# Project products of the attention stages: four 128x32 column tiles in place of the whole array

## The diff under test

The project job calls `product_of`, which is `in_strips` while attention runs, in place of `whole_product`. `in_strips` cuts the 128 columns of the weights, which are the 128 output partitions, into four tiles of 32, and issues one matmul for each, all four with the same moving data. The calls, the accumulation and the place of the results in PSUM stay. A job has 16 products in place of 4.

```diff
                 elif kind == "project":
                     taken("hidden", i, CHUNKS - 1)
                     for m in range(CHUNKS * j, CHUNKS * (j + 1)):
                         n, chunk = m // CHUNKS, m % CHUNKS
-                        last = whole_product(to[:, 128 * n:128 * (n + 1)], 128, tiles.hidden[:, chunk, 128 * n:128 * (n + 1)],
+                        last = product_of(to[:, 128 * n:128 * (n + 1)], 128, tiles.hidden[:, chunk, 128 * n:128 * (n + 1)],
                                          w_project[:, chunk, :], chunk == 0, chunk == CHUNKS - 1)
```

## The computation

```python
x = x + conv(group_norm(x))
t = to_tokens(x)
def attn_block(x):                       # x = layer norm of t
    q = qz_ring(heads(x) + rx_theta)     # 16 heads of 8
    ctx = softmax(q @ q.T / sqrt(8)) @ q
    x1 = ln(x + ctx @ w_comb.T + b_comb)
    zf = cos(x1[..., :8]) * cos(ry_theta)
    h = relu(zf @ w1.T + b1)             # 512 hidden units: job "hidden"
    ffn_out = h @ w2.T + b2              # job "project"
    return ln(x1 + ffn_out)
t = t + attn_block(ln(t))
t = t + top2_of_8_experts(ln(t))
```

## The kernel as it stood

| what | value |
|---|---|
| time, median of 3 | 611.22 us |
| the profiled execution's own time | 610.77 us |
| its span (slowest core) | 609.0 us |
| mean granted TensorE clock of the cores | 0.986 to 0.994 |
| TensorE matmuls busy | 555.9 us, 91% |
| TensorE weight loads busy | 195.1 us, 32% |
| ScalarE busy | 506.6 us, 83% |
| VectorE busy | 423.8 us, 70% |
| exponentials of the attention | 512, 482.7 us busy |
| sums of the attention | 2048 records, 267.5 us busy |
| project products in attention, `w_project,hidden` | 192 records, 26.7 us busy, 286 ns mean |
| their weight loads | 192 records, 22.9 us busy, 191 ns mean |
| the chain of waits, by engine | TensorE 51%, ScalarE 25%, VectorE 19% |

### Profiler output for the unedited kernel

The page is one execution under the profiler, slowest core; times in us unless marked ns, Lnnn a source line. Parts: engine busy times, 40 slices in busy tenths (PEclk is TensorE's granted clock), DMA queues, the critical chain, the costliest instruction groups (busy, mean ns, idle before and its releaser), DMA issues.

```text
span 609.0 us, 12061 instructions; the slowest of 8 cores (604.4 to 609.0 us)
## 1 busy us (share of the span) xinstructions
PE 555.9 (91%) x4834; PEld 195.1 (32%) x4834; DVE 423.8 (70%) x1125; ACT 506.6 (83%) x595; POOL 182.1 (30%) x228
## 2 busy tenths in 40 slices
PE   5997899899989999999988999999889888988897
PEld 1441232223222333323222332223234121422675
DVE  6596766787965877767765778566645687576874
ACT  0029998989999988999999889999987998878733
POOL 4000001215125123136845042148602405043120
PEclk7999999999999999999999999999999999989998
DMA  6010000103410000042120000330210000000020
GB/s 185 2 34 2 1 2 3 34 1 101 147 71 2 2 1 1 1 128 82 44 57 6 2 1 1 91 120 22 67 18 1 2 1 1 1 2 1 2 52 19
DMA packets 23432, 19.92 MB, mean 33 GB/s; under 512 B 14240, under 2 KB 15976, under 8 KB 23376
## 3 DMA queue, kind: packets, MB, share of 16 engines
q1 hardware_dynamic: 21088, 18.23, 10.3%
q10 hardware_dynamic: 2288, 0.92, 0.7%
HBM read 10.68 MB, written 8.39 MB: 31 GB/s over the span
## 4 chain that ended last, share of the span: by engine, by line
PE 51%; ACT 25%; DVE 19%; POOL 2%; issue 2%; DMA 1%; DVEq 0%; POOLq 0%; ACTq 0%
ACT probs L1054 24%; PE sums_acc L788 19%; PE scores L767 7%; PE bank L803 6%; PE bank L692 6%; PE bank L808 4%; PE scores L677 2%; PE scores L803 2%; DVE block_stats L1326 1%; DVE hidden L1664 1%; POOL rstd L1092 1%; DMA sums<-in_conv_w 1%; PE scores L799 1%; DVE context L1558 1%; PE sums_acc L692 1%
## 5 line engine op out<-in xcount | busy, mean ns | idle before, releaser
L1054 ACT ACTIVATE probs<-scores 128x1024 f32<-128x1024 f32 x512 | 482.7, 1052 | 64.7 <-PE scores L767 62.2
L788 PE MATMUL sums_acc<-probs,values 128*32 128x512 f32 x2048 | 267.5, 605 | 1.9 <-DVE sums L1549 1.6
L767 PE MATMUL scores<-keys_queries 32*128 32x512 f16 x1024 | 101.2, 385 | 24.3 <-ACT probs L1054 21.8
L1090 POOL TENSOR_TENSOR variance<-token_stats,eps 128x4 f32<-128x4 f32 (+1 forms) x35 | 10.5, 300 | 252.9 <-DVE token_stats L1329 252.8
L767 PEld LDWEIGHTS scores<-keys_queries 32*128 32x128 f16 x1024 | 25.8, 91 | 148.5 <-ACT probs L1054 110.1
L788 PEld LDWEIGHTS sums_acc<-probs,values 128*32 128x32 f32 x2048 | 43.4, 108 | 71.2 <-issue 63.9
L1128 POOL TENSOR_TENSOR hidden<-hidden 128x512 f32<-128x512 f32 x22 | 28.4, 1290 | 70.0 <-DVE x L1657 43.3
L692 PE MATMUL bank<-padded,w_conv 128*128 128x512 f16 x189 | 47.3, 393 | 1.5 <-DVE padded L1320 1.5
L1664 DVE TENSOR_TENSOR hidden<-bank,gates_unscaled 128x512 f32<-128x512 f32 x44 | 30.2, 686 | 21.7 <-PE bank L808 21.6
L808 PE MATMUL bank<-w_expert,normed 128*32 128x512 f16 x528 | 37.2, 385 | 5.6 <-DVE hidden L1664 3.3
L1092 POOL TENSOR_TENSOR rstd<-variance,minus_half 128x4 f32<-128x4 f32 (+1 forms) x35 | 34.2, 977 | 2.7
(11 more groups left out here) (293 smaller groups left out, 657.3 us busy)
## 6 DMA issues: line engine op xcount, KB each, us to landing
key_rows<-turned SPq DMA_DIRECT2D x12, 256.0 KB
query_rows<-turned SPq DMA_DIRECT2D x12, 256.0 KB
keys_queries<-key_rows SPq DMA_DIRECT2D x12, 256.0 KB
keys_queries<-query_rows SPq DMA_DIRECT2D x12, 256.0 KB
image<-in_x SPq DMA_DIRECT2D x3, 512.0 KB, 3.4
out_image<-image_out SPq DMA_DIRECT2D x32, 32.0 KB, 2.0
sums<-in_conv_w SPq DMA_DIRECT2D x1, 576.0 KB, 5.9
image<-in_x SPq DMA_DIRECT2D x2, 256.0 KB, 3.2
```

Source lines behind the costliest of these rows:

```text
L767: last = nc.tensor.matmul(scores[pair % 3][:, head % 2 * HALF:(head % 2 + 1) * HALF], keys[rows, quad, 128 * blk:128 * (blk + 1)], queries ...
L788: last = nc.tensor.matmul(sums_acc[STRIP * head:STRIP * (head + 1), :], values[:, blk, 8 * (quad // 2) + 2 * head + quad % 2, :], probs[:, ...
L1054: nc.scalar.activation(probs[:, at % RING, :], scores[at % 3][:, :], ACT.Exp, scale=SCORE_SCALE).then_inc(probs_ready, 1)
```

## On the chip

The kernel needs nearly the same time, 0.39% less.

The changed kernel took 609.39 us (median of 6 runs, 609.30 to 609.93) against 612.02 us for the kernel before on the same chip (6 runs, 611.13 to 612.62). The ratio is 0.9961, 95% interval 0.9948 to 0.9974: 0.39% faster, 2.6 us where 4.4 us were forecast.

A forecast was written before the change was run, and what follows sets the result against it. TensorE was taken to set the pace around the project jobs: sixteen single jobs save 3.8 us and six pairs 1.4 us, 5.2 us, cut to 4.4 us for VectorE waits, giving 606.8 us, between 604.5 and 613.0 us.

The forecast's parts named there:

- TensorE sets the pace around the project jobs: Groups with project jobs: ScalarE idles 0.47 us waiting for scores, so it gets TensorE's saving at once and keeps it.
- The waits on VectorE: Between the project groups: a little taken off the 5.2 us saving, leaving 4.4 us.
- The size of a job: Project job in strips: 0.11 + 4 x 0.22 = 0.99 us; with the sums 1.85 us against 2.09 us.
- The strip loads of a job: Weight loads of a project job: 32 strip loads would take 0.64 us, still under the stream of products.
- The gain for a group: Groups with project jobs: 0.24 us saved, whether the group holds one job or two.
- the earlier start from the router product: Start of the project job: as the router product in strips, 0.86 us after the sums start, not 1.00 us.
- The strongest way to the other side: Project job: short strip sets do not overlap, 0.33 us each, job 1.32 us, total 614.6 us; chance of slower 0.19.
- the sum, taken at an unchanged clock: Whole kernel: sixteen single jobs save 3.8 us, six pairs 1.4 us; 4.4 us forecast after VectorE waits, no clock term.
- its 5.2 us: All project groups: saving before the deduction for VectorE waits, 3.8 us from single jobs and 1.4 us from pairs.

## Afterwards

### Why the prediction was right in direction and too large

The main cause of the measured 2.6 us: a project job in column tiles follows the column tiles of the sums without a changeover of the array. That is worth 0.22 us in each of the 22 groups that hold project jobs, 4.8 us in all and 4.6 us between cores of equal clock; and about 1.9 us of it are given back, because behind TensorE's short idle gaps, which now come earlier, the granted clock falls more often.

**TensorE sets the pace around the project jobs, so a saving there passes on: right.** ScalarE's idle time before its exponentials fell from 0.47 to 0.26 us in a group with a project job, and the way from the first to the last project product of the whole images shortened by 4.1 us. Between cores at a mean clock of 0.989 the span fell from 608.3 to 603.7 us. The waits on VectorE, for which something was taken off, cost next to nothing: 4.8 us in the groups gave 4.6 us.

**The size of a job: right.** Sums and job were put at 1.85 us in place of 2.09 us; on the chain they measure 0.99 + 0.87 = 1.86 us. Both parts of it held: the job was to begin 0.86 us after the start of the sums and to last 0.99 us, and on the timeline it begins after 0.88 us and the next scores follow 0.99 us later (1.00 and 1.09 us before). The strip loads of a job were put at 0.64 us and were busy for 0.13 + 0.79 = 0.92 us, without holding up the products. The gain for a group was put at 0.24 us for one job or two and is 0.22 to 0.23 us for either.

**The reason for it, which the prediction did not name.** It took the earlier start from the router product, which has the form of the sums, without saying what the whole-array products lose. The runs show it. Products on the whole array are not slower one by one: two jobs in a group took 1.98 us before against 1.09 us for one, so four more products cost 0.89 us, and in strips 1.75 - 0.87 = 0.88 us. The loss is paid once per changeover. With the first product of each job whole and the rest in strips a job took 1.21 us, more than all whole (1.09 us) or all in strips (0.87 us), and the kernel 4.3 us more than before; a job then changes over twice, for 0.20 and 0.13 us. The Trainium skill, in "TensorEngine Tiling (Array Packing)", Key Properties, says that "Changing tiling mode (not just tile) drains the TensorE"; the 0.20 and 0.13 us agree with it. How much of the 0.20 us is the drain and how much the first load, which for the whole array began together with its product, while four strip loads ran under the sums, was not separated.

**The strongest way to the other side did not come.** Sets of four strips with 128 columns do overlap from one to the next: with one set of a job issued twice, five in place of four, the job takes 1.09 us against 0.87 us, so a further set costs 0.22 us and not 0.33 us.

**The step that failed: the sum, taken at an unchanged clock.** The prediction took a little off its 5.2 us for waits on VectorE, to forecast 4.4 us, and put the clock at nothing without a reason. The mean granted clock of the cores fell from 0.9902 to 0.9869. Over the 19 undisturbed executions of the kernel before that shared a chip with four of the experiments, a core's span grows by 0.57 us for each 0.001 of clock, so this costs 3.3 x 0.57 = 1.9 us, and 4.6 - 1.9 = 2.7 us is what is left of the mean span (607.4 to 604.7 us) and of the time (612.02 to 609.39 us). The 0.9902 comes from other executions of the kernel before than those of the comparison, of which only one has its clocks on record (0.9906). On the second chip on which both kernels ran, with the cores chosen alike, the clock was 0.9894 and 0.9873 and the mean span fell from 607.8 to 604.2 us: 3.6 us, and 2.1 x 0.57 = 1.2 us for the clock. So the clock takes a part of the gain that differs from one comparison to the next.

The low stretches follow gaps that were there before: 2.4 us with TensorE busy 0.70 us left the clock whole at the end of a core of the kernel before, and 2.4 us with 0.74 us of work was followed by half the clock in the changed one, for about 1.5 us. Two runs say that timing is behind it. With nothing but 1.75 us of filler added in step 1 the clock came back to 0.9905 and the filler cost no mean span (604.4 us, against 604.2 us without it on the same chip). With filler in every group, more strips and the timing of before, it came back to 0.9894. So the strips themselves are not what lowers it. With the change in the two steps that have one job to a group, which leaves out six of the improved groups, the clock stayed at 0.9897 and the kernel took 607.62 us against 611.32 us, 3.7 us less, at least as much as the whole change brought on its chip. Why the clock falls behind a given gap on one core and not on another is not shown by any run.

The Trainium skill, in "TensorE: Matmul & The Clock Gate", Part 1, describes the window over which TensorE's activity is watched for its clock as free-running, not restarted by the kernel. That equal gaps end differently from core to core, and that a shift alone changes how often the clock falls, agrees. Which shift is good cannot be read from these runs beforehand.

### What to carry to other kernels

Give a short job the tile form of its neighbours on TensorE: here the gain was one changeover, 0.2 us, for each place where the forms meet, whatever the number of products, and mixing both forms within a job was worse than either. Count the meeting places, not the products. In a kernel with short idle gaps on TensorE, such as the 2.4 us with 0.7 us of work here, compare versions at equal granted clock before trusting a difference under 0.5%, and take the mean over many executions. A shift is worth a try, but the one tried here, 1.75 us of filler, raised the clock only by as much as it cost.

### What the runs showed of the hardware

- A changeover costs in both directions: 0.20 us from column tiles to the whole array in fp32, 0.13 us back. Drain and first load are not separated in this.
- Products of 128 columns in four column tiles, each with its own fp32 load, run at 0.87 us for 32 records, 27 ns a record, with no cost for four times the instructions: 0.22 us for a set, the time of one whole product in a row of them (0.89 / 4).
- Work added to a kernel can be free: 1.75 us of filler left the mean span at 604.4 us (604.2 us without it), because the clock rose from 0.987 to 0.9905. The one undisturbed execution with it took 609.42 us, against 608.59 and 609.30 us without it.
- A low-clock stretch behind the gap before the last expert products cost about 1.5 us.
